# A long tower kernel on eight cores: first loads in order of use, input rows ahead of their windows, phase tables beside other stages, loops written out

**Profile.** One profiled execution on the slowest core, in us unless ns is written; L12 is line 12 of the kernel. 1 busy time (PEld: TensorE's weight loads), 2 busy tenths in 40 slices (PEclk: granted clock), 3 DMA queues, 4 the chain that ended last, 5 costly groups with the idle time before them and its releaser, 6 DMA issues. The chain is left out here.

```text
span 1937.9 us, 33761 instructions; the slowest of 8 cores (1922.0 to 1937.9 us)
## 1 busy us (share of the span) xinstructions
PE 1655.9 (85%) x9180; PEld 1181.4 (61%) x9180; DVE 1107.4 (57%) x3667; ACT 762.5 (39%) x1503; POOL 124.1 (6%) x367
## 2 busy tenths in 40 slices
PE   2799998789997899998739988997997999777887
PEld 2475576565576566667426665665665666665755
DVE  3745446645345444534578856865884886444444
ACT  2325532325531233321316645654653654223232
POOL 1110010100010000000010000000100010000100
PEclk9989998989888899998969999999999999888898
DMA  5200000000001300000000021021002102100000
GB/s 145 72 1 2 1 1 1 1 1 1 1 1 48 135 1 1 1 1 1 1 10 24 1 105 34 1 98 40 1 1 105 33 2 104 51 21 10 1 1 3
DMA packets 14470, 51.49 MB, mean 27 GB/s; under 512 B 2344, under 2 KB 7208, under 8 KB 12360
## 3 DMA queue, kind: packets, MB, share of 16 engines
q1 hardware_dynamic: 14280, 49.22, 8.0%
HBM read 43.02 MB, written 0.10 MB: 22 GB/s over the span
## 5 line engine op out<-in xcount | busy, mean ns | idle before, releaser
L2195 PE MATMUL psum<-hidden,tables 128*128 128x372 f32 x1024 | 402.6, 476 | 2.0 <-DVE hidden L2235 2.0
L404 PE MATMUL psum<-nothing_bf,ident_bf 124*124 124x248 bf16 x2181 | 288.7, 299 | 99.8 <-PEq L389 81.2
L404 PEld LDWEIGHTS psum<-nothing_bf,ident_bf 124*124 124x124 bf16 x2181 | 273.3, 154 | 111.9 <-issue 111.7
L2205 ACT ACTIVATE hidden<-psum 128x372 f32<-128x372 f32 x512 | 245.8, 482 | 168.3 <-PE psum L2179 151.5
L2179 PE MATMUL psum<-score_parts,pair_of_keys 128*128 128x372 f32 x512 | 308.0, 605 | 0.0
L2235 DVE SCALAR_TENSOR_TENSOR hidden<-psum,hidden 128x372 f32<-128x372 f32 x512 | 270.3, 540 | 58.6 <-ACT hidden L2205 53.5
L2195 PEld LDWEIGHTS psum<-hidden,tables 128*128 128x128 f32 x1024 | 182.9, 189 | 65.6 <-issue 5.8
L2179 PEld LDWEIGHTS psum<-score_parts,pair_of_keys 128*128 128x128 f32 x512 | 96.7, 189 | 59.5
L398 ACT ACT_TABLE_LOAD x48 | 61.6, 1283 | 139.4 <-PEq L389 139.3
L1611 DVE TENSOR_TENSOR expert_hidden<-expert_hidden,psum 128x372 f32<-128x372 f32 x144 | 75.6, 542 | 62.6 <-ACT expert_hidden L1594 62.3
L1594 ACT ACTIVATE expert_hidden<-psum,weights_sequences 128x372 f32<-128x372 f32 x144 | 77.9, 571 | 55.8 <-PE psum L1547 55.5
(11 more groups left out here) (501 smaller groups left out, 2649.3 us busy)
## 6 DMA issues: line engine op xcount, KB each, us to landing
tables<-in_tables SPq DMA_DIRECT2D x10, 2048.0 KB, 12.2
windows<-in_x SPq DMA_DIRECT2D x12, 504.0 KB
score_parts<-score_parts SPq DMA_DIRECT2D x64, 93.0 KB, 2.2
key_head_weights<-in_head_weights SPq DMA_DIRECT2D x10, 288.0 KB, 12.1
layer_weights<-in_layers SPq DMA_DIRECT2D x5, 480.0 KB, 3.5
tables<-in_pack_late SPq DMA_DIRECT2D x1, 1872.0 KB, 7.5
weights_own<-in_pack_own SPq DMA_DIRECT2D x1, 1692.0 KB, 13.6
weights_heads<-in_pack_heads SPq DMA_DIRECT2D x1, 1352.0 KB, 8.0
```

The lines of the kernel that those rows point to most:

```text
L404: pe.matmul(self.bank(bank)[0:P, 0:2 * P], self.identb[:, :], self.still[:, :], start=True, stop=True)
L2195: pe.matmul(KV(u), self.TABLES[u // 2][:, 128 * c:128 * c + 128], PK(m), start=(c == 0), stop=(c == NC - 1)).then_inc(s["pv_ready"], 1)
L2205: act.activation(E(n), Z(n), ACT.Exp).then_inc(s["exp_ready"], 1)
```

**Old kernel.**

| | us |
|---|---|
| median of 3 runs | 1936.9 (1935.12 to 1937.85) |
| the profiled execution's own time | 1939.4 |
| its span, slowest core (core 7) | 1937.9 |
| spans of all cores | 1922.0 to 1937.9 |
| busy: PE, DVE, ACT, POOL | 1655.9, 1107.4, 762.5, 124.1 |
| mean granted TensorE clock | 0.927 to 0.936 |

**Task.**

```python
h = _L0_tok_ref(x, ...)          # softmax over windows of 9 rows:
    score = einsum('nwsu,u->nws', tanh(qry[:, :, None, :] + key + b), v)
    out = einsum('nwsc,nws->nwc', x_win, softmax(score, axis=2))
h = h + _L0_attn_ref(_layernorm(h), ...)     # causal relu(q k) v
h = h + _L0_ffn_ref(_layernorm(h), ...)      # mixture, 8 experts + 1 shared, top 2:
    hid = gelu(einsum('bsd,edf->bsef', x, W1p) + b1p)
    routed = einsum('bsed,bse->bsd', einsum('bsef,efd->bsed', hid, W2p) + b2p, mask)
h = h + _L1_attn_ref(_layernorm(h), ...)     # running sums with phases:
    cos_p, sin_p = cos(base_phases[:Lc]), sin(base_phases[:Lc])
    retrieved = cumsum(value * cos_p, 1) * cos_p + cumsum(value * sin_p, 1) * sin_p
h = h + _L1_ffn_ref(...); h = h + _L2_attn_ref(...)   # attention layers
h = h + _L2_ffn_ref(...)     # product keys: 8 heads, top 16 of 64 x 64 keys
h = h + _L3_attn_ref(...)    # inner transformer of 4 layers
h = h + _L3_ffn_ref(...)     # attention and a mixture on the core's own tokens
```

**Modification.** The packs are cut anew and loaded in order of use: a small first pack, the scoring weights, then the input rows alone (`load_centres`), the phases, the rest of the windows, the other weights. The first transposes wait for the single rows, the windows are waited for where they are weighed. The phase block goes: its range reduction is done by GpSimd beside the scoring stage, its sines by ACT beside the weighing, and the low parts of the mixture weights by GpSimd beside the first norm; most memsets move with the reduction. The two first mixtures get a function of their own, with four hidden banks instead of two, pairs in batches of two, and the experts inside the column parts. Both hardware loops are written out. Not shown: calls of `keep` that are added or altered by 0.4 to 3.0 us, and counts of semaphores that follow from the rest.

```diff
 
-PARTS = ("shared", "begin", "sequences", "heads", "own", "late")
+PARTS = ("first", "begin", "phases", "shared", "sequences", "heads", "own", "late")
 LATE = ("f3_w1", "f3_w3", "own_cos4", "own_sin4", "own_mask")
...
+    part_of = lambda k: ("late" if k in LATE else "first" if k in ("ident", "two_eyes", "later", "half_pi") else "phases" if k == "phases" else
+                         "begin" if first(k, "tok_", "a0_v", "a0_o") else
                          "sequences" if first(k, "a0_", "m0_", "h1_") else "heads" if k in ("f1_heads", "f1_gate") else
...
+    def load_centres(self, sp):
+
+        x, windows = self.dram["x"], self.X9.rearrange("p (q t) c -> p q t c", t=NT)
+        for q in range(self.seqs):
+            src = bass.AP(x.tensor, x.offset + q * LIN * D, [[D, P], [P * D, NT], [1, D]])
+            sp.dma_start(windows[:, q, :, 0:D], src).then_inc(self.centres, 16)
+        src = bass.AP(x.tensor, x.offset + ((NT - 1) * P + WIN - 1) * D, [[D, P], [LIN * D, self.seqs], [1, D]])
+        sp.dma_start(windows[:, :, NT - 1, (WIN - 1) * D:], src).then_inc(self.centres, 16)
+
...
-            src = bass.AP(x.tensor, x.offset + t * P * D, [[LIN * D, NSEQ], [D, P], [1, WIN * D]])
+            c, e = (D if b == 0 else 0), (WIN - 1 if b == 0 and t == NT - 1 else WIN) * D
+            src = bass.AP(x.tensor, x.offset + t * P * D + c, [[LIN * D, NSEQ], [D, P], [1, e - c]])
             rows = src[self.seqs * b:self.seqs * (b + 1)].rearrange("o p c -> p o c")
-            for a, e in SPRAYED:
-                sp.dma_start(windows[a:e, :, t, :], rows[a:e]).then_inc(self.windows, 16)
-
-    def wait_windows(self, engine):
-
...
-                self.wait_windows(pe)
+                if b == 0:
+                    pe.wait_ge(self.centres, 16 * (self.seqs + 1))
+                else:
+                    self.wait_windows(pe, b)
...
+            if b == 0:
+                self.reduce_phases(block)
...
+            if b == 0:
+                @block.vector
+                def _(dve):
+                    self.wait_windows(dve, 0)
+
+                @block.gpsimd
+                def _(pool):
+                    self.wait_windows(pool, 0)
+
...
+            if b == 0:
+                self.first_tables(block)
...
+                        ("k", self.wx("a0_k"), xt, (self.KH, self.KL), None)],
+                  beside=self.low_weights if b == 0 else None)
...
+    def gated_mixture(self, into, src, gate, hidden, hidden_bias, out_w, bias, experts, parts):
...
+        s, nt = self.s, into.shape[1]
+        np_, slots = len(parts), 8
+        N = 2 * np_ * experts
+        per_part = 2 * experts
+        split = lambda n: (n // 2 % experts, n // per_part, n % 2)
+        w = lambda n: parts[n // per_part][1]
+        U = lambda n: self.bank(n % 4)[:, 0:w(n)]
+        B = lambda j: self.bank(4 + j % 2)[:, 0:w(2 * j)]
+        O = lambda h: self.bank(6 + h % 2)[:, 0:parts[h][1]]
+        G = lambda n: self.HB[:, n % slots, 0:w(n)]
+        cols = lambda h: slice(parts[h][0], parts[h][0] + parts[h][1])
...
+        batches = [list(range(a, min(a + 2, pairs))) for a in range(0, pairs, 2)]
+        END = 8
...
+            @block.tensor
+            def _(pe):
+                def first(n):
+                    e, h, c = split(n)
+                    if n >= 4:
+                        pe.wait_ge(s["hidden_act"], n - 3)
+                    for k, wt in enumerate(hidden(e, c)):
+                        last = pe.matmul(U(n), wt, src[:, cols(h)], start=(k == 0), stop=(k == 1))
+                    last.then_inc(s["hidden_ready"], 1)
...
+                for i in range(len(batches) + 1):
+                    if i < len(batches):
+                        for j in batches[i]:
+                            first(2 * j)
+                            spread(j)
+                            first(2 * j + 1)
+                    if i >= 1:
+                        pe.wait_ge(s["hidden_used"], 2 * batches[i - 1][-1] + 2)
+                        for j in batches[i - 1]:
+                            e, h, _ = split(2 * j)
+                            if e == 0:
+                                biases(h)
+                            second(j)
...
+                for h in range(np_):
+                    if h == np_ - 1:
+                        self.keep(pe, 0.8, 2)
+                    pe.wait_ge(s[copied(h)], h // 2 + 1)
+                    for t in range(parts[h][0] // P, (parts[h][0] + parts[h][1]) // P):
+                        pe.matmul(self.bank(t // NT)[0:P, D * (t % NT):D * (t % NT) + D], self.QT[:, P * t:P * t + P],
+                                  self.w("two_eyes"), start=True, stop=True).then_inc(s["turned"], 1)
...
+    def reduce_phases(self, block):
+
+        s, ph, k, r = self.s, self.w("phases"), self.C2[:, 0:L], self.TRIG
         round_up = 12582912.0
         parts = [6.28125, 0.0019352436065673828, 6.357301884918343e-08]
-        with self.block() as block:
...
-                link(dve.tensor_scalar(k, ph, 0.15915494309189535, None, ALU.mult))
-                link(dve.tensor_scalar(k, k, round_up, None, ALU.add))
-                link(dve.tensor_scalar(k, k, -round_up, None, ALU.add))
-                link(dve.scalar_tensor_tensor(r, k, -parts[0], ph, ALU.mult, ALU.add))
-                link(dve.scalar_tensor_tensor(r, k, -parts[1], r, ALU.mult, ALU.add))
-                link(dve.scalar_tensor_tensor(r, k, -parts[2], r, ALU.mult, ALU.add))
-                dve.tensor_scalar(r, r, PI_DOWN, -PI_DOWN, ALU.min, ALU.max).then_inc(s["phase_ready"], 1)
...
+        @block.gpsimd
+        def _(pool):
+            link = self.chain(pool, s["step_pool"])
+            pool.wait_ge(self.begun, 16)
+            link(pool.tensor_scalar(k, ph, 0.15915494309189535, None, ALU.mult))
+            link(pool.tensor_scalar(k, k, round_up, None, ALU.add))
+            link(pool.tensor_scalar(k, k, -round_up, None, ALU.add))
+            link(pool.tensor_scalar(r, k, -parts[0], None, ALU.mult))
+            link(pool.tensor_tensor(r, r, ph, ALU.add))
+            for part in parts[1:]:
+                link(pool.tensor_scalar(self.C1[:, 0:L], k, -part, None, ALU.mult))
+                link(pool.tensor_tensor(r, r, self.C1[:, 0:L], ALU.add))
+            link(pool.tensor_scalar(r, r, PI_DOWN, -PI_DOWN, ALU.min, ALU.max))
+            for rows in (self.C1[D:128, :], self.C2[D:128, :], self.G1, self.ONES):
+                link(pool.memset(rows, 1.0))
+            link(pool.memset(self.RES, 0.0))
+            link(pool.memset(self.GT2, 0.0))
...
+    def first_tables(self, block):
+
+        s, r = self.s, self.TRIG
+
+        @block.scalar
+        def _(act):
+            self.tables(act, ACT.Sin)
+            act.activation(r[0:D, :], r[0:D, :], ACT.Abs).then_inc(s["step_act"], 1)
+            act.wait_ge(s["step_act"], 1)
+            act.activation(r[0:D, :], r[0:D, :], ACT.Sin, bias=self.w("half_pi")[0:D, :], scale=-1.0).then_inc(s["step_act"], 1)
+            act.activation(r[D:128, :], r[D:128, :], ACT.Sin).then_inc(s["step_act"], 1)
+            act.wait_ge(self.arrived, 16 * 3)
+            act.activation(self.MW[:, 0, :], self.mixture_weights, ACT.Copy).then_inc(s["first_part"], 1)
+            act.activation(self.MB[:, 0], self.wx("m0_b2"), ACT.Copy).then_inc(s["first_part"], 1)
+
+    def low_weights(self, block):
+
+        @block.gpsimd
+        def _(pool):
+            pool.tensor_tensor(self.MW[:, 1, :], self.mixture_weights, self.MW[:, 0, :], ALU.subtract).then_inc(self.s["step_pool"], 1)
...
-        with self.loop(PKH // 2, holds=ACT.Exp) as g:
+        for g in range(PKH // 2):
             self.key_pair(g)
...
-        with self.loop(DEPTH // 2) as g:
+        for g in range(DEPTH // 2):
             self.inner_layer(g * 2, 0)
             self.inner_layer(g * 2 + 1, 1)
...
-    t.HB = t.sb("expert_hidden", [128, 6, WIDE])
+    t.HB = t.sb("expert_hidden", [128, 8, WIDE])
...
-            t.load(sp, "shared", s["loaded"])
+            t.load(sp, "first", s["loaded"])
             t.load(sp, "begin", s["loaded"])
+            t.load_centres(sp)
+            t.load(sp, "phases", t.begun)
             t.load_windows(sp, 0)
-            sp.dma_start(mixture, dram["mixture"]).then_inc(t.begun, 16)
+            t.load(sp, "shared", t.arrived)
             t.load(sp, "sequences", t.arrived)
+            sp.dma_start(t.mixture_weights, dram["mixture"]).then_inc(t.arrived, 16)
 
         @block.gpsimd
         def _(pool):
             link = t.chain(pool, s["step_pool"])
-            for rows in (t.XT[D:128, :], t.C1[D:128, :], t.C2[D:128, :], t.G1, t.ONES):
-                link(pool.memset(rows, 1.0))
-            link(pool.memset(t.RES, 0.0))
+            link(pool.memset(t.XT[D:128, :], 1.0))
             link(pool.memset(t.VO[D:128, :], 0.0))
-            link(pool.memset(t.GT2, 0.0))
-            link(pool.memset(t.GT2[:, :, E0:E0 + 1], 1.0))
 
         @block.vector
         def _(dve):
@@ -2540,9 +2681,8 @@
```

(99 more changed lines are left out.)

57 lines of the change are left out of this document (19 added, 38 removed).

**After the run.** Run time went down by 3.0%.

| | before | after |
|---|---|---|
| median, us | 1937.38 of 4 runs (1935.12 to 1938.36) | 1879.5 of 4 runs (1875.54 to 1880.98) |
| profiled execution: span, clock of its slowest core | 1937.9, 0.931 (core 7) | 1878.6, 0.948 (core 1) |

The ratio is 0.970, with a 95% interval of 0.9682 to 0.9717: 57.9 us less, where 61 were forecast. The sum came out, two of its terms did not.

What follows compares the result with a forecast made beforehand. TensorE, busy for 85% of the span, was taken as the bound, with gains where it idles: head 22, mixtures 23 and loops 16 us sum to 61 us, so 1876 us, with 8 chances in 10 between 1858 and 1898 us.

Steps and rivals of the forecast that it cites:

- the head's 22 us: Kernel start: first transposes at 40.11 us move to near 13 us, 27 us gone, 5 us allowed back, net 22 us.
- their 23 us: Two mixtures: four hidden banks end TensorE's waits, 0.30 us times 36 pairs, twice, 22 us; the ends give 1 us.
- 5 us lost again to a longer scoring stage: Head: GpSimd's passes and memsets probably outlast the scoring stage, and TensorE starts it cold; 5 us allowed.
- its other side: Head gains nothing (GpSimd 35 us and more), written-out code waits every turn, hidden tiles stay slow: 1942 us; slower 0.03.
- nine matmuls at 0.17 us: Mixtures: TensorE's nine matmuls for a pair need 1.53 us, against 1.83 us a pair before.
- The loops, forecast 16 us: Key loop's later turns: 4 us waiting and over 1 us cold clock, three times, 16 us; other loop about nothing.
- its slow start: Key loop's later turns: 0.79 us a matmul against 0.34 us at first entry, over 1 us of cold clock each.
- The rival: Loops: written-out code waits for its instructions at every turn; part of the prediction's 1942 us side, slower 0.03.

**Why the total came out and the head did not.**

The kernel got 57.9 us faster, from 1937.4 to 1879.5 us, by three things: loops written out, mixtures with four hidden banks, and useless matmuls placed anew. Undone one at a time, they cost 19.2, 12.9 and some 19 us. The kernel before, run again beside these, took 1940.8 us, 3.5 us more than above, so each of the three may be some 4 us too large, and what the new head costs too small by as much. The new order of the head, to which the prediction gave 22 us, brought nothing: without it the kernel ran in 1868.3 and 1872.7 us, not slower. That the predicted sum of 61 us was near is luck: the head's 22 us did not come and the mixtures gave about half of their 23 us, while the matmuls, which the prediction left out, gave as much.

**The head, forecast 22 us, measured none.** The prediction had the first transposes near 13 us, 27 us earlier, waiting for small packs and single rows only, and 5 us lost again to a longer scoring stage. Three steps of it failed.
- The first transposes wait for more than the rows. Their start moved from 37.0 to 19.7 us (medians of the cores), 17.3 us, though the last packet of the rows had landed at 10.9 to 11.8 us. TensorE waited for the end of the first block, in which SyncE went on issuing the window loads and the other packs: on all eight cores the transposes start 0.56 to 0.59 us behind SyncE's last issue, which ended at 17.9 to 20.1 us. The five other kernels with the new head keep this distance (at most 0.60 us), with issues that end at 17.3 to 20.8 us. No run moved these loads out of the block; at most some 8 us lie there.
- GpSimd beside the scores costs far more than 5 us. Its passes took 2.1 to 2.6 us each (one 1.3 us, two 1.8 us), and VectorE's ten additions took 15.05 us (13.5 us on four of the cores) instead of 8.5 to 9.1 us. Of the 17.3 us, 15.3 us were left where the additions start, 10.1 us where they end, and 5.0 us at the softmax, for which GpSimd's last memset held the stage open to 53.4 us, 3.9 us behind VectorE's last copy (medians). With the passes left out the additions took 8.52 us, the softmax started 11.6 us earlier and the kernel took about 13 us less. That GpSimd would outlast the stage was foreseen; that it slows VectorE was not. The passes' price of 4.7 ns a column, which the prediction gave to its other side, was too high: 2.1 to 2.6 us for 744 columns is about 3 ns, and the ten took 20.8 us instead of 35 us.
- Nothing was set down for the subtraction of the weights beside the first norm. It held a VectorE instruction of 0.17 us for 2.72 us; TensorE then idled 3.09 us, its clock fell to 0.51 and 40 products took 12.2 us instead of 8.0 us. With the subtractions left out the clock stayed at 1.00, the stage took 35.7 instead of 44.0 us, and the kernel 1871.3 us.

The Trainium skill, "SBUF — State Buffer", section "Who interferes with whom", says that a VectorE instruction with two SBUF inputs contends with a GpSimd instruction that reads SBUF, not with one that only writes it. The traces agree on the reads: ten additions of two SBUF inputs took 15.05 us beside passes that read and 8.52 us without them; of memsets, 1.4 us lay beside these last. The same section says that `tensor_scalar` can enter a mode that takes the ports shared with GpSimd, and that whichever issues first then has them for the whole instruction. The instruction that took 2.72 us is such a `tensor_scalar`, and it ended with the subtraction, as this has it; no row shows its mode.

**The mixtures, forecast 23 us, measured 11 to 13 us.** The step was right: two banks let TensorE wait, and four took a pair from 1.81 us to 1.65 us. The size was off. The prediction counted nine matmuls at 0.17 us, 1.53 us a pair, though four of them had taken 0.85 us, 0.21 us each; in the trace two pairs, 18 matmuls, take 3.30 us with no wait of TensorE between them, 0.18 us each. So 0.18 us of the 1.83 us before went, not 0.30 us, which over 72 pairs is 13 us and not 22 us. And part of the 17 us by which these stretches shrank came without the new function: with the old mixtures in the changed kernel they took 202.5 us, before 208.4 us.

**The loops, forecast 16 us, measured 16 to 19 us.** With the hardware loops put back the kernel took 1898.7 us, and the key section 16.4 us more. TensorE waited 4.7 to 6.5 us at two of three returns and then took about 0.6 us a matmul; written out, every later turn begins after about 1 us at 0.34 us. The step was right; only its slow start was set too low: before, the eight first matmuls of most later turns took 5.3 us instead of 2.74 us, 2.6 us and not a little over 1 us. The rival, that code written out waits for its instructions as well, isn't borne out by any of the three later turns. The Trainium skill, "Runtime: NRT & Kernel Launch", section "Instruction fetch mechanics", says that prefetch is sequential and a taken branch out of its window must fetch first; the waits put down to "issue" at the returns agree, though no row here shows the fetch itself, and one return in three waited 1.45 us only.

**The useless matmuls, forecast none, measured some 19 us.** The prediction gave the altered `keep` calls no term. With all of them as before the kernel took 1899.1 us. About 4 us of that lie in the inner layers, where calls differ; 9.8 us lie in the key section, whose loop has the same calls in both: there the granted clock fell to 0.57 around the end of the third turn of one kernel and stayed at 1.00 in the other. That the clock is the loss is shown; why these calls decide it so far away is not.

**What is left.** The effects undone one at a time don't add up to 57.9 us: 19.2, 12.9 and 19 us, less the 7 to 11 us that the head costs, are 40 to 44 us. No run assigns the remainder, but the traces show where some of it lies. TensorE's clock stood at its lower level for 263 us of the span before and for 178 us after (medians of the cores). In the first memory stage before, six cores took 81.1 us, 22 to 23 us of them at the lower level, and two 74.9 us, with 7 us; in the changed kernel all took 75.2 to 76.5 us, with 7 to 10 us, and none of the parts put back alone brought the 81 us back. There, and in the key section with the old calls, a microsecond at the lower level cost about 0.4 us (6.2 us for 15, 9.8 us for 24). At that price, an estimate, the 85 us fewer are worth some 34 us of the 57.9 us; this includes what the loops and the useless matmuls won by the clock.

**What to carry to other kernels.**

Loads put in order of use bring their data early, but an engine that waits for the end of a block waits also for the engine that is still issuing the later loads in it: look at where the issue ends, not only at where the data lands. Before work moves to GpSimd "beside" a stage, look at what VectorE does there: beside GpSimd's passes and its subtraction the stage got longer by VectorE's waits as well as by GpSimd's time, and a small VectorE instruction on the chain can be held for the rest of a large one of GpSimd. What an earlier start is worth is read at the next meeting of all engines, and again at the one behind it. Fillers that keep TensorE's clock up are part of the price list: changing them moved as much time here as writing out the loops.

**What the runs showed that was not expected.**

- 40 useless matmuls took 6.65 us before, partly at the lower clock (0.66 in that stretch), and 4.42 us after, at the full one. Fixed by count, they then ended sooner, and with VectorE held by the subtraction they left a gap of 3.09 us that cost the clock; without the subtraction the same 4.42 us left 0.43 us.
- The third turn of the key loop with the same instructions took 157.2 us or 162.9 us, by the clock alone.
- While the rows of 256 bytes streamed, from 6 to 9 us, the DMA moved 72 GB/s; while the window rows of about 2 KB streamed, from 11.5 to 20 us, 246 GB/s (core 1). No run tells the size of the rows from the pace of their issue.
